# Where the load of the experts' up weights stands in SyncE's order, in a fused attention and mixture-of-experts kernel

## The edit

SyncE waited for the end of the attention's last product and for all 16 scatters of the third batch, and then issued the two loads of 3,072 KB into `up_sb` and the one of 3,072 KB into `down_sb`. Now it issues the two loads into `up_sb` after the first of these waits. The load into `down_sb` still waits for the scatters.

```diff
             sp.wait_ge(pv_done, 4 * NG * B)
-            for j in range(TJ):
-                sp.wait_ge(disp[j], 16 * TOPK * (B - 1))
             for k in range(KD):
                 sp.dma_start(up_sb[:, k * E * 2 * DM:(k + 1) * E * 2 * DM],
                              up[k * P:(k + 1) * P, :]).then_inc(up_ld, 16)
+            for j in range(TJ):
+                sp.wait_ge(disp[j], 16 * TOPK * (B - 1))
             sp.dma_start(down_sb[:, :], down).then_inc(up_ld, 16)
             sp.wait_ge(pad_s, 16 * (E + 1))
             sp.wait_ge(tab_s, 1)
```

## The program it belongs to

```python
h = layernorm(x) * (1 + ca) + sa
x = x + ga * attention(h)            # 16 heads of 16; softmax(q k^T) v, then @ wo.T
h = layernorm(x) * (1 + cb) + sb
x = x + gb * moe(h)
# moe: shared part: sigmoid(h @ sgw.T) * (silu(h @ sg.T) * (h @ su.T)) @ sd.T, width 512
#      experts: 32 of width 96, the 4 best of each token, by softmax of h @ gate_w.T
#      gu = h @ gate_up[e].T;  y = (silu(gu[:, :96]) * gu[:, 96:]) @ down[e].T;  out += weight[e] * y
```

## Baseline

| what | value |
| --- | --- |
| time, median of 3 runs (lowest to highest) | 622.24 us (620.27 to 624.95) |
| the profiled execution: its time, its span | 624.93 us, 623.2 us |
| TensorE busy, share of the span | 92% |
| TensorE's share of the chain that ended last | 83% |
| the two loads of `up_sb` from `in_up`: issued at, to landing (median) | 367.4 and 367.8 us, 14.1 us |
| the load of `down_sb`: issued at, to landing | 368.2 us, 30.9 us |
| first matmul that reads `up_sb` | 434.1 us |
| last product of the attention with the values (line 849) | 345.0 to 346.1 us |

### One profiled run, no edit

How to read it: one execution, slowest core, us unless ns; L and a number is a source line. 1 busy time by engine, 2 the same in 40 slices (tenths; PEclk the granted TensorE clock), 3 DMA queues, 4 the chain that set the end, 5 groups by cost and what they waited for, 6 DMA issues and landing times.

```text
span 623.2 us, 10737 instructions
## 1 busy us (share of the span) xinstructions
PE 570.5 (92%) x3118; PEld 314.3 (50%) x3119; DVE 371.2 (60%) x860; ACT 255.6 (41%) x519; POOL 219.4 (35%) x284
## 2 busy tenths in 40 slices
PE   4989999999999999999999997998999999999281
PEld 3453233333423334333243755466987988988160
DVE  6385666777688776887755555643534444444183
ACT  3114545655766556654567030101333443444000
POOL 6100000000302823047030871560465766667352
PEclk9967998999999999999999997999999999999687
DMA  6251134100401314112000249622455555552393
GB/s 219 44 167 51 36 112 125 30 19 6 108 17 35 113 40 99 28 51 93 4 1 2 95 184 363 162 77 81 126 151 156 166 157 171 157 147 50 131 411 132
DMA packets 42343, 67.18 MB, mean 108 GB/s; under 512 B 9291, under 2 KB 32212, under 8 KB 41948
## 3 DMA queue, kind: packets, MB, share of 16 engines
q1 hardware_dynamic: 30208, 45.62, 25.2%
q0 software_dynamic: 7680, 16.87, 7.8%
q10 hardware_dynamic: 4416, 4.20, 2.0%
HBM read 38.93 MB, written 27.51 MB: 107 GB/s over the span
## 4 chain that ended last, share of the span: by engine, by line
PE 83%; DVE 6%; DMA 4%; issue 3%; ACT 1%; SPq 1%; POOL 1%; POOLq 0%; ACTq 0%; DVEq 0%
PE ps L836 21%; PE ps L849 10%; PE ps L1062 9%; PE ps L933 7%; PE ps L1083 6%; PE ps L927 5%; PE ps L785 4%; PE ps L1051 3%; PE ps L807 3%; PE ps L794 3%; PE ps L862 2%; DVE max_q L1166 2%; DMA up_sb<-results 2%; PE ps L1073 2%; PE ps L771 1%
## 5 line engine op out<-in xcount | busy, mean ns | idle before, releaser
L1166 DVE TENSOR_REDUCE max_q<-ps 128x1 f32<-128x512 f32 x256 | 163.8, 685 | 75.9 <-PE ps L807 74.3
L665 ACT ACTIVATE probs<-ps 128x512 f32<-128x512 f32 x256 | 138.2, 596 | 104.8 <-PE ps L836 104.4
L807 PE MATMUL ps<-k_rows,q_rows 31*128 31x512 f32 x512 | 150.4, 683 | 1.5 <-DMA k_rows<-qk_raw 1.5
L836 PE MATMUL ps<-q_rows,k_rows 32*128 32x512 f32 x512 | 145.3, 652 | 1.1 <-DVE max_q L1166 0.9
L518 POOL DMA_INDIRECT results<-y_sb,dest x96 | 94.6, 985 | 72.9 <-ACT y_sb L715 37.9
L836 PEld LDWEIGHTS ps<-q_rows,k_rows 32*128 32x128 f32 x512 | 41.5, 186 | 71.1 <-ACT probs L665 53.0
L1062 PE MATMUL ps<-up_sb,oT 128*128 x384 | 70.9, 328 | 1.1 <-issue 0.9
L849 PE MATMUL ps<-probs,v_ext 128*32 128x512 f32 x512 | 68.9, 611 | 0.0
L1062 PEld LDWEIGHTS ps<-up_sb,oT 128*128 128x128 f32 x384 | 61.3, 190 | 2.2 <-issue 2.0
L1083 PE MATMUL ps<-down_sb,e_hidT 96*128 x192 | 49.9, 383 | 3.8 <-ACT e_hidT L723 3.8
L471 POOL TENSOR_TENSOR rstd<-veps,mhalf 128x4 f32<-128x4 f32 x4 | 4.1, 1037 | 133.9 <-DVE veps L1248 133.9
(11 more groups left out here) (173 smaller groups left out, 705.5 us busy)
## 6 DMA issues: line engine op xcount, KB each, us to landing
xe<-dispatched SPq DMA_DIRECT2D x96, 129.0 KB, 2.2
up_sb<-results SPq DMA_DIRECT2D x16, 512.0 KB, 7.6
up_sb<-in_up SPq DMA_DIRECT2D x2, 3072.0 KB, 14.1
dispatched<-pad_rows SPq DMA_DIRECT2D x33, 129.0 KB, 4.2
down_sb<-in_down SPq DMA_DIRECT2D x1, 3072.0 KB, 30.9
x<-in_x ACTq DMA_DIRECT2D x4, 512.0 KB, 4.6
q_rows<-qk_raw SPq DMA_DIRECT2D x64, 32.0 KB, 1.9
k_rows<-qk_raw SPq DMA_DIRECT2D x64, 32.0 KB, 1.9
```

The source lines that it names most:

```text
L665: act.activation(probs[:, u % 8, :], ps[:, st_bank(t.b, g, u), :], ACT.Exp).then_inc(exp_done, 1)
L807: pe.matmul(ps[:, banks[u % len(banks)], :], q_rows[32 * i:32 * i + ONE, b % 2, g, qt * P:(qt + 1) * P], k_rows[32 * i:32 * i + ONE, b % 2 ...
L836: pe.matmul(ps[:, st_bank(b, g, n), :], k_rows[32 * i:32 * i + 32, b % 2, g, kt * P:(kt + 1) * P], q_rows[32 * i:32 * i + 32, b % 2, g, :] ...
L1166: dve.tensor_reduce(max_q[:, g % 2, qt, i:i + 1], ps[:, banks[(16 * g + n) % len(banks)], :], AXX, ALU.max).then_inc(max_done, 1)
```

## Expected

TensorE was taken to bound the kernel, with 92% of the span. The sum was 622.2 + 6.2 (late power less slack) + 1.5 (lower clock), about 630 us; predicted 629.9 us, range 621.5 to 635.

## Measured

Run time went up by 1.5%.

The changed kernel takes 632.7 us (median of 10 runs, 631.31 to 634.72), the kernel before 624.08 us beside it (10 runs, 620.24 to 625.63). The ratio is 1.0151, with an interval of 1.0125 to 1.0176: slower by 1.5%. The profiled execution took 630.99 us with a span of 629.2.

The account below looks back on a forecast made before the run.

Parts of the forecast that it names:

- one chain: Third batch's scatters slowed by early up loads, power 8.5 us later, VectorE's eviction late, 6.2 us arriving at TensorE.
- The loads are off the path: Up weights land some 50 us before their first reader; issuing them at 346.1 instead of 367.4 us removes nothing.
- their stop of 5.6 us: Fourth batch's scatters gain 5.6 us but end at 417 us, ahead of the shared part at 424: off the path.
- How late the power comes: GpSimd's power behind round 2 of the third batch's scatters, at 358.8 us before, comes 8.5 us later.
- The load window: The 6.3 MB of up loads hold the DMA engines from about 348 to 363 us, at 442 GB/s.
- The slack: The product at 363.35 us could have started at about 361.0, so 2.3 us of the power's lateness cost nothing.
- The clock: A longer TensorE stop at 363 us costs about 1.5 us more through a lower granted clock.
- What comes behind: Everything behind the stop, up to the experts, is in order on a busy TensorE and gives little back.
- The way to the other side: Scatters keep most of their pace beside the up loads; power at most 2.3 us late, 622 us; chance of within 1% 0.36.

## Looking back

### Why the prediction was right, and which sizes were off

I had predicted 629.9 us, in a range of 621.5 to 635, and slower by over 1% as the likeliest outcome, through one chain: early loads slow the third batch's scatters; the power for the fourth batch's norm stands behind them in GpSimd's order; VectorE waits for it and evicts late; TensorE stops. The measured 632.7 against 624.08 us is that chain. Of the 2.8 us between forecast and result, 1.8 lie in the kernel before, which I had put at 622.24 and which took 624.08 us beside the changed one.

**The main cause.** The power comes 9.4 us late because the scatters ahead of it share the DMA engines with the up loads, and TensorE, which bounds the kernel, stops for 6.82 us at a product whose bank VectorE has not evicted. With the loads still early and only the power moved ahead of the third round of scatters, the kernel took 622.7 us, as much as the kernel before (622.87). With the loads left late and only the power moved behind the scatters' landing, it took 629.15 us. So the early loads cost time through the order of GpSimd; no other cost of them showed: with the power ahead of the third round, late loads took 626.22 us, more than early ones. The equality of 622.7 and 622.87 us holds two differences that cancel: that kernel reaches the experts 2.2 us sooner in its profile, by a shorter choice of the experts and faster matmuls behind it, and takes 2.6 us longer from there.

The places, as distances in us from the start of the attention's last products, from the profiles. The first column is that start itself, the last the first matmul of the expert tiles:

| kernel | last products | power | product behind it | transposes of the 4th batch | product behind the choice | first expert tile |
| --- | --- | --- | --- | --- | --- | --- |
| before | 345.02 | 13.79 | 18.33 | 20.04 | 33.24 | 87.46 |
| changed | 342.30 | 23.23 | 25.32 | 28.67 | 42.65 | 95.54 |
| loads early, power a round earlier | 344.91 | 12.11 | 18.33 | 20.05 | 32.26 | 85.29 |
| loads late, power behind the landing | 342.25 | 21.25 | 23.33 | 26.90 | 39.88 | 91.41 |
| one load early | 342.26 | 18.76 | 20.84 | 23.68 | 38.19 | 91.38 |
| loads early, 3 KB rows | 342.59 | 15.50 | 18.33 | 20.04 | 35.30 | 88.55 |
| loads late, power a round earlier | 342.44 | 12.11 | 18.32 | 20.04 | 34.96 | 88.35 |

The last column's lines, of the kernel before and of the changed one:

```profile
432.48 0.63 PE L1051 MATMUL ps<-ident,xe 128*128 128x128 f32 x4 [1.48 <-DVE gtmp L1397]
437.84 0.63 PE L1051 MATMUL ps<-ident,xe 128*128 128x128 f32 x4 [1.45 <-DVE gtmp L1397]
```

**The loads are off the path.** I had said that nobody waits for the up weights. Right: in the changed kernel they land within some 17 us of the start of the last products and their first reader comes 97 us after it, so nothing was gained by their earlier landing. That the fourth batch's scatters, freed of these loads, would gain their stop of 5.6 us and that this is off the path was right too: the stop is gone, and TensorE's first matmul of the experts waits for VectorE.

**How late the power comes.** I had put the power that the fourth batch's norm needs 8.5 us later; it was 9.4. My own working did not give 8.5: with the third round issued by about 368 us the power, which began at 358.8 before, is 9.2 us late. The load window, 15 us at some 440 GB/s, was right (15.8 us to landing, 418 and 442 GB/s in the two windows from 346 to 358 us). What I had too small is the tail: counted from the last products, I had the second round landed by 19.0 us, and its last scatter landed at 21.7. The last scatter of the first round, issued 0.1 us before the first load, was caught too and took 8.68 us; the one that waited for it took 11.49 and landed at 364.0 us, over 4 us after the loads were in.

**The slack.** This is how late the power may come before TensorE stops. I had read 2.3 us from the profile before; it is 2.5. In every profile the product starts at 18.33 us or at 2.08 to 2.09 us behind the start of the power, whichever is later. The delay at TensorE was 7.0 instead of 6.2 us.

**The clock.** I had put 1.5 us for matmuls at a lower granted clock after the stop. From the product to the transposes 1.64 us more were spent, with a granted clock of 0.50 of full speed, that is the lower of the two levels, 1.2 GHz, in the window from 364 to 370 us. I had not seen that some of it comes back, at the product behind the choice of the experts: behind the second stop the 16 matmuls took 5.11 instead of 6.40 us.

**What comes behind.** I had said that everything behind gives little back. It also takes a little: the choice of the experts took 8.44 instead of 7.65 us on VectorE. The sum at the first expert tile is 7.0 + 1.6 + 0.8 - 1.3 = 8.1 us, and 8.7 at the end of the span. My sum was 6.2 + 1.5 = 7.7.

**The way to the other side.** The strongest case against a loss was that the scatters might keep their pace and the power stay within its slack, at 622 us. With the long rows they did not. With the same loads cut into rows of 3 KB the power was 1.7 us late and that stop did not occur, at 625.25 us; so this way was open by the form of the load. That run changed the number of loads with the length of the rows, and which of the two did it was not told apart.

**What stays open.** From the first expert tile to the end, the seven profiles took 190.7 to 193.8 us, and no run explains this spread. So the time of the kernel with early loads and the power a round earlier equals that before, although it reaches the experts 2.2 us sooner in its profile. The start of the attention's last products, ahead of anything that the edits move, also lies between 342.25 and 345.02 us. Differences of 2 to 3 us between these kernels are read from the stage, not from the total.

### What to carry to other kernels

A load that nobody waits for is not free when it is moved: look at which transfers are then in flight, and which instruction stands behind their wait in an engine's order. Here a 1 us power had a slack of 2.5 us and stood behind twelve scatters. Put short work that another engine waits for ahead of waits on transfers, or leave the bulk load where nothing small is in flight; then check in the profile what the moved engine's other work falls upon.

### What the runs showed of the hardware

A small scatter was slow beside a large load, and less so where the load had short packets. Without a load a scatter of 128 rows of about 1 KB landed in 2.5 us (median). Beside two loads with rows of 24 KB two of them took 8.68 and 11.49 us in the chain, and one was issued every 3 us. With the same bytes in rows of 3 KB, as 16 loads instead of two, they landed in 6.1 us (median) and were issued every 1.4 to 2.4 us. The Trainium skill, "DMA: Bandwidth & Descriptors", section "Queues, rings and completion order", says that each DMA engine goes round between the queues that have work and changes only after a whole packet; the two runs agree, with load packets of 21.7 and 2.7 KB and 1.06 and 1.68 MB of scatters in the same 21 us.

VectorE instructions of a fraction of a microsecond stretch while GpSimd multiplies. A conversion of 128x16 numbers took 0.17 us with GpSimd idle and 1.16 beside it; in the changed kernel the first subtraction of the choice took 1.07 us instead of 0.27. Of seven profiles, the two whose choice met a GpSimd multiplication only in its first 1.2 or its last 0.3 us had it in 6.7 us, the others in 7.65 to 9.7. The Trainium skill, "SBUF — State Buffer", section "Who interferes with whom", says that GpSimd and VectorE share one pair of ports, that a VectorE instruction with two inputs in SBUF contends there with a GpSimd instruction that reads SBUF, and that in VectorE's 2-port modes whoever comes first holds the pair for its whole instruction while the other stands still. The trace agrees: in the changed kernel the subtraction, which has two such inputs, ends at 378.02 us, just after the multiplication that began before it.

```profile
376.70 1.17 POOL L483 TENSOR_TENSOR h_odd<-h_odd,mod_b 128x512 f32<-128x512 f32 x1
376.95 1.07 DVE L1271 TENSOR_TENSOR ex<-lg,v 128x128 f32<-128x128 f32 x1
```

The load of the down weights, 96 rows of 32 KB, took 17.0 us by itself in the changed kernel, while the two up loads together, each of the same 3,072 KB but in 128 rows, took 15.8 us (median) and so went at more than twice that rate. Why was not tried.
